# A shorter lag for transposes and value products, a second value buffer, and the order of two DMA groups, in a fused chain of three attentions, two MLPs and two memory fusions

## The chip, the cores and the metric

The kernel runs on one core of a Trainium2 chip. The core has TensorE (PE), VectorE (DVE), ScalarE (ACT), GpSimd (POOL) and SyncE (SP), each with an instruction queue of its own; they meet at semaphores. PE writes to PSUM, eight banks of 128 x 512 f32. The metric is the device time of one execution in microseconds (us). Every run lists the granted TensorE clock as a share of 2.4 GHz; its two levels are 1.0 (2.4 GHz) and 0.5 (1.2 GHz).

## What is computed

Input x is (16, 128, 256): 16 batches of 128 tokens of 256 features; the context is (16, 128, 128). Layer 0 is self-attention with two experts chosen per token, cross-attention on the context, and a gated MLP; layer 1 is attention on the context with a key mask (here media attention) and an MLP with GELU; layers 2 and 3 fuse in the context as a memory. The change touches the three attentions. Layer 0, cut:

```python
x = rms_norm(hidden_states, ln_in_w)
mixed = jnp.where(vm, x @ v_qkv, x @ l_qkv)
q, k, v = ... 16 heads of 16
q, k = apply_rotary(q, k, position_ids, l)
ctx = sdpa(q, k, v, causal=True)
attn_out = jnp.where(vm, ctx @ v_dense, ctx @ l_dense)
hidden_states = residual + attn_out
ci = rms_norm(hidden_states, ln_post_cross_w)
cctx = sdpa(ci @ cq_w, encoder_outputs @ ck, encoder_outputs @ cv, causal=False)   # 16 heads of 8
hidden_states = hidden_states + cctx @ cdense_w
```

Media attention is the same without rotation, with 16 heads of 64, a key mask, and a gated sum into x.

## The kernel before

**Tiling.** Four groups (GROUPS) of four batches (GROUP, 512 tokens, GT columns). x stays in SBUF, features on partitions. Each attention runs over quads: four heads (QUAD) of one batch. A group has 16 quads (QUADS), an attention 64.

**The pipeline over quads** is the class Attention. Its four methods give each engine a loop over steps n. In step n
- PE does the scores of quad n (line 410), the value products of quad n - VALUE (line 424), and the transposes of quad n - TURN (line 436). Scores wait for the mask (or, without one, the exponentials) of quad n - 2, as their PSUM pair holds two quads.
- DVE masks quad n and takes row maxima (line 479; in cross-attention one reduction, line 485), takes the reciprocal of the sums of quad n - 1 (line 492), takes finished value products out of PSUM (post), and copies the transposes of quad n - TURN to SBUF (line 504).
- ACT does the four exponentials of quad n (line 453), POOL multiplies quad n - 1 by its reciprocals (line 463).

TURN is 3 and VALUE 5. The buffers follow: p holds TURN + 1 quads, pt holds VALUE - TURN + together quads. In media attention together is 2: scores and value products are done for two quads at once, in every second step.

**Work between the steps.** Each method calls between(n, slot) up to three times a step. around() splits n into group g and step at = 0 to 15, and puts in it work of the next group (front), of the group before (back), and of the own group (own). So the order of each engine is written out by hand in tables of (at, slot). In self-attention the front of group g + 1 is, on PE, mean (the squares' mean, step 2), project (q and k, steps 6 to 9) and values (steps 12 and 14, two batches each); back is output of group g - 1 (two products in step 5, slots 1 and 2), which needs all of `mixed`, the write of post (line 653). take_values copies a batch's values from PSUM into val: batch 0 on DVE in step 13, batch 1 on ACT in step 13, batch 2 on ACT in step 1 of the own group, batch 3 on DVE in step 5 of the own group. val is one buffer: a batch's values may only be overwritten when the value products of the group before have read them.

**PSUM banks 6 and 7** are shared by mean, project, values and output, and each user waits until the one before has been taken out.

**Stacks.** q and k go into the scores as three bfloat16 parts. ACT and DVE split them (class Split; `parts`), and SP's queue moves each part with DMAs of 128 KB into a stack of rows (stack_rows, line 550): 24 a group in self-attention, 12 in cross-attention. At the end of step 15 PE waits for the whole stack of the next group.

**SP's queue in cross-attention** issues for group 0 the context, then load_weights(eng, 2), three transfers of 1408 KB for the MLP two stages on, and then the 12 stack DMAs.

**Lines that the profile names.** 281 and 279 root, 295 mean, 319 scaling, 351 plain products, 653 `mixed`, 769 and 771 take_values on ACT and DVE, 777 the sum into x, 837 POOL's masked, 1481 the post of media attention, 306 its centring.

## Time and profile before

| | us |
|---|---|
| three timed runs | 1293.45, 1303.57, 1298.2 |
| median | 1298.2 |
| the profiled execution | 1314.09 |
| its span | 1312.3 |
| PE busy | 1075.6 (82%) |
| DVE busy | 700.2 (53%) |
| ACT busy | 618.4 (47%) |
| POOL busy | 340.0 (26%) |

The profile is one execution, and slower than the timed ones; its mean granted clock was 0.895. A busy share is a mean over stages with different limits. Self-attention lies from about 56 to 310 us of the span, cross-attention from 348 to 524, the expert MLP to 764, media attention to 1060; behind it stand the second MLP and the fusions. A wait is put down to the semaphore that came last; "issue" marks one for which the profile shows no releaser.

### The profile page before, as it was taken

Reading aid. Unit: us, or ns where it says so; the run is one execution under the profiler, and the core shown is the slowest. Engines: PE = TensorE matmul, PEld = TensorE weight load, DVE = VectorE, ACT = ScalarE, POOL = GpSimd, SP = SyncE. Lnnn points to the kernel's source line nnn. Section 1 sums busy time; section 2 is a strip of 40 time slices with the busy share of each in tenths; the row PEclk is TensorE's granted clock in tenths of the full one; section 3 lists DMA queues with packets and bytes.
Section 4 is the critical chain, followed back from the end, with each engine's and each line's share of the span. In section 5 each row is a group of like instructions: output and inputs, shape, how many; then the busy total and the mean of one; then the engine's idle time right before and its main releaser. Section 6 shows DMA issues by size and latency. Waiting matters only on the chain. (4 is left out here: it accounts for less than half of the span.)

```text
span 1312.3 us, 18537 instructions
## 1 busy us (share of the span) xinstructions
PE 1075.6 (82%) x5792; PEld 678.9 (52%) x5792; DVE 700.2 (53%) x2071; ACT 618.4 (47%) x2044; POOL 340.0 (26%) x279
## 2 busy tenths in 40 slices
PE   3577778777288999799999889898998888886885
PEld 1335344543154455578888335454545546675663
DVE  3457484765366676666453245636546624442664
ACT  1336263453365675634432255524435445533775
POOL 3033333234133344810110122312314230003210
PEclk9888898889567566999999899999999989888998
DMA  5203030302421010200000200000000000001001
GB/s 189 97 2 96 0 97 1 97 1 74 122 57 39 19 49 1 97 1 0 0 0 1 73 9 1 9 1 9 0 1 1 1 20 1 0 0 52 1 16 49
DMA packets 32743, 42.27 MB, mean 32 GB/s; under 512 B 2576, under 2 KB 27792, under 8 KB 32528
## 3 DMA queue, kind: packets, MB, share of 16 engines
q1 hardware_dynamic: 31808, 40.38, 9.6%
q8 instruction: 42, 0.69, 0.2%
q10 hardware_dynamic: 848, 0.83, 0.2%
q14 instruction: 45, 0.37, 0.1%
HBM read 20.23 MB, written 2.10 MB: 17 GB/s over the span
## 5 line engine op out<-in xcount | busy, mean ns | idle before, releaser
L463 POOL TENSOR_TENSOR p<-p,recip 128x512 f32<-128x512 f32 x192 | 209.0, 1089 | 534.1 <-DVE recip L492 534.1
L453 ACT ACTIVATE p<-masked,nmax 128x128 f32<-128x128 f32 x512 | 198.7, 389 | 241.2 <-DVE nmax L479 240.1
L504 DVE COPY pt<-pair 128x512 f32<-128x512 f32 x192 | 130.8, 682 | 150.5 <-PE pair L436 150.3
L436 PE MATMUL pair<-ident,p 128*128 128x128 f32 x768 | 143.3, 320 | 1.2 <-POOL p L463 0.4
L358 PE MATMUL pair<-hid_part,w_part 128*128 128x512 f32 x456 | 121.3, 407 | 11.3 <-DVE hid_part L1782 10.4
L436 PEld LDWEIGHTS pair<-ident,p 128*128 128x128 f32 x768 | 98.3, 160 | 58.7 <-issue 48.0
L453 ACT ACTIVATE p<-pair,nmax 128x128 f32<-128x128 f32 x256 | 90.7, 374 | 78.4 <-DVE nmax L485 74.5
L358 PE MATMUL pair<-xe,w_part 128*128 128x512 f32 x480 | 117.9, 396 | 3.4 <-DVE hid L1275 2.2
L424 PE MATMUL pair<-pt,val 128*32 128x128 f32 (+1 forms) x1536 | 101.1, 317 | 13.3 <-DVE pt L504 13.2
L358 PEld LDWEIGHTS pair<-hid_part,w_part 128*128 128x128 f32 x456 | 89.4, 197 | 32.3 <-issue 13.3
L358 PEld LDWEIGHTS pair<-xe,w_part 128*128 128x128 f32 x480 | 91.0, 190 | 24.8 <-DVE hid L1275 3.1
L453 ACT ACTIVATION_READ_ACCUMULATOR p<-masked,nmax 128x1 f32 x512 | 95.7, 187 | 0.0
L424 PEld LDWEIGHTS pair<-pt,val 128*32 128x32 f32 (+1 forms) x1536 | 50.4, 126 | 71.2 <-issue 48.5
L351 PE MATMUL pair<-norm_xn,weights_b 128*128 128x512 f32 x144 | 71.9, 639 | 8.5 <-DVE norm_xn L319 4.4
L479 DVE CUSTOM_DVE_ANT_0 masked<-pair,bias_row 128x128 f32<-128x128 f32 x256 | 58.8, 286 | 34.7 <-PE pair L410 34.6
L351 PE MATMUL pair<-xe,weights_a 128*128 128x512 f32 x128 | 61.3, 626 | 19.4 <-DVE rot_s L744 6.2
L358 PE MATMUL pair<-xn_part,w_part 128*128 128x512 f32 x240 | 65.2, 415 | 11.5 <-ACT w_part L1739 6.0
L479 DVE CUSTOM_DVE_ANT_0 masked<-pair,causal 128x128 f32<-128x128 f32 x256 | 58.5, 284 | 21.1 <-PE pair L410 21.1
L295 PE MATMUL pair<-norm_sq,mean_w 128*128 128x512 f32 x56 | 39.2, 803 | 35.3 <-DVE norm_sq L301 21.2
L2142 POOL TENSOR_TENSOR x_part<-x_t,x_part 128x1024 fp32r<-128x1024 f32 x8 | 18.8, 2354 | 173.0 <-ACT x_part L2055 173.0
L358 PEld LDWEIGHTS pair<-xn_part,w_part 128*128 128x128 f32 x240 | 47.4, 198 | 26.0 <-issue 16.0
L1534 PE MATMUL pair<-q,weights_b 128*128 128x512 f32 x128 | 57.8, 598 | 0.8 <-DVE q L1481 0.8
(199 smaller groups left out, 1737.7 us busy)
## 6 DMA issues: line engine op xcount, KB each, us to landing
weights_b<-parts SPq DMA_DIRECT2D x36, 128.0 KB
stack<-parts SPq DMA_DIRECT2D x36, 128.0 KB
q_stack<-parts SPq DMA_DIRECT2D x24, 128.0 KB
k_stack<-parts SPq DMA_DIRECT2D x24, 128.0 KB
weights_a<-parts SPq DMA_DIRECT2D x24, 128.0 KB
context<-in_ctx SPq DMA_DIRECT2D x8, 256.0 KB, 3.3
weights_a<-in_w SPq DMA_DIRECT2D x2, 1024.0 KB, 6.9
out_x<-x_t SPq DMA_DIRECT2D x4, 512.0 KB, 3.1
```

The source lines that it names most:

```text
L295: mm = eng.matmul(self.square_bank, mean_w[:], self.sq[:, c, :], start=c == 0, stop=c == chunks - 1)
L351: mm = eng.matmul(to, w, x, start=n == 0, stop=n == len(factors) - 1)
L358: mm = eng.matmul(to, w, x, start=start and n == 0, stop=stop and n == len(passes) - 1)
L424: mm = eng.matmul(self.place(bank[4 + u % 2], k, h), self.value(g, b, q, h), self.pt[:, k % self.depth, h, :], start=self.first(q), stop=True,
L436: mm = eng.transpose(t_pair[:, m % 2, h * SEQ:(h + 1) * SEQ], self.p[:, m % (TURN + 1), h, :], ident[:])
L453: e = eng.activation(self.p[:, n % (TURN + 1), h, :], src, ACT.Exp, bias=self.nmax[:, n % 2, h:h + 1], scale=scale, accum_out=self.sums[:, ...
L463: eng.tensor_tensor(self.p[:, m % (TURN + 1)], self.p[:, m % (TURN + 1)], self.recip[:, m % (TURN + 1)].unsqueeze(2).to_broadcast([P, QUAD ...
L479: eng.tensor_tensor_reduce(out=self.masked[:, n % 2, h, :], in0=s_pair[:, n % 2, h * SEQ:(h + 1) * SEQ], in1=self.mask(g, b), scale=-1.0, ...
L504: eng.tensor_copy(self.pt[:, m % self.depth].rearrange("p h k -> p (h k)"), t_pair[:, m % 2, :]).then_inc(s["pt_ready"].sem, 1)
L1534: mm = eng.matmul(bank[6 + m], w_o1[:, t, m * P:(m + 1) * P], q[g % 2][:, t, :], start=t == 0, stop=t == TILES - 1)
L2142: eng.tensor_tensor(x_parts[1][:], x(u), x_parts[0][:].bitcast(F32), ALU.subtract)\
```

## The change

- TURN goes from 3 to 2 and VALUE from 5 to 4, in all three attentions. p shrinks from four quads to three; pt keeps its three (in media attention four).
- In self-attention val becomes two buffers, by the group's parity: the old one, and for odd groups the last 1024 columns of weights_b and rest_mask, both unused then. POOL clears them too.
- values takes one batch a step, in steps 11 to 14; take_values follows in steps 12 and 14 on DVE and 13 and 15 on ACT. The own tables are gone, but for a wait of PE.
- output stands in steps 4 and 5, slot 0, one product each, and the sums into x in slot 0 of steps 5 and 6.
- In cross-attention load_weights(eng, 2) is issued behind the stacks of group 0.

```diff
-TURN, VALUE = 3, 5
+TURN, VALUE = 2, 4
...
-            val = sb("val", [P, GROUP, HEADS // QUAD, QUAD, TILE], F32, own)
+            val_even = sb("val", [P, GROUP, HEADS // QUAD, QUAD, TILE], F32, own)
+            half_val = GROUP * HEADS * TILE // 2
+            val_odd = [weights_b[:, weights_b.shape[1] - half_val:], rest_mask[:].bitcast(F32)]
...
-                return b in (1, 2)
-
-            def values(eng, g, first):
-                if first == 0:
-                    eng.wait_ge(s["rot_part"].sem, s["rot_part"].upto(g, 8))
-                for b in (first, first + 1):
-                    if first:
-                        out_of = s["v_out_a"] if on_act(b) else s["v_out_d"]
-                        eng.wait_ge(out_of.sem, out_of.upto(g, 1))
...
+                return b % 2 == 1
+
+            def values(eng, g, b):
+                if b < 2:
+                    eng.wait_ge(s["rot_part"].sem, s["rot_part"].upto(g, 6 + 2 * b))
+                else:
+                    out_of = s["v_out_a"] if on_act(b) else s["v_out_d"]
+                    eng.wait_ge(out_of.sem, out_of.upto(g, 1))
...
-                    elif at in (12, 14):
-                        values(eng, g, at - 12)
+                    elif 11 <= at < 15:
+                        values(eng, g, at - 11)
                 elif (at, slot) == (15, 2):
                     eng.wait_ge(s["stacked"].sem, s["stacked"].upto(g, 4 * SLOTS))
-                    for out_of in (s["v_out_a"], s["v_out_d"]):
-                        eng.wait_ge(out_of.sem, out_of.upto(g, 1))
...
-                if (at, slot) == (8, 0):
+                if (at, slot) == (3, 0):
...
-                if at == 5 and slot > 0:
-                    output(eng, g, slot - 1)
+                if at in (4, 5) and slot == 0:
+                    output(eng, g, at - 4)
...
-                if g:
-                    att.wait(eng, "ctx_ready", QUADS * (g - 1) + HEADS // QUAD * (b + 1))
+                if g >= 2:
+                    att.wait(eng, "ctx_ready", QUADS * (g - 1))
...
-                if at in (5, 6) and slot == 2:
+                if at in (5, 6) and slot == 0:
                     add(eng, g, at - 5)
...
-                    step(eng.memset(val[:], 0.0))
+                    for some in [val_even[:]] + val_odd:
+                        step(eng.memset(some, 0.0))
...
-                        if g == 0:
-                            load_weights(eng, 2)
                         if g >= 2:
                             att.wait(eng, "scores_ready", QUADS * (g - 1))
                         for part in range(3):
                             split.part_there(eng, g, 0, part)
                             for i in range(2):
                                 stack_rows(eng, stack[g % 2][i], split.parts[0][:, :, i, :], i, part, 0, SLOTS)
+                        if g == 0:
+                            load_weights(eng, 2)
```

Three places in the order of the engines' instructions. First PE in self-attention, second group, steps 4 to 6: scores read the stacks (weights_b, weights_a), value products read pt, transposes read ident, the output products read `mixed`, project reads xe. Before:

```order
L410 MATMUL pair<-weights_b,weights_a 128x128 x4
L424 MATMUL pair<-pt,val 32x128 x4
L351 MATMUL pair<-mixed,weights_a 128x512 x4
L436 MATMUL pair<-ident,p 128x128 x4
L351 MATMUL pair<-mixed,weights_a 128x512 x4
L410 MATMUL pair<-weights_b,weights_a 128x128 x4
L351 MATMUL pair<-xe,weights_a 128x512 x4
```

In the changed kernel the same place begins one step earlier:

```order
L410 MATMUL pair<-weights_b,weights_a 128x128 x4
L351 MATMUL pair<-mixed,weights_a 128x512 x4
L424 MATMUL pair<-pt,weights_b 32x128 x4
L436 MATMUL pair<-ident,p 128x128 x4
L410 MATMUL pair<-weights_b,weights_a 128x128 x4
L351 MATMUL pair<-mixed,weights_a 128x512 x4
L424 MATMUL pair<-pt,weights_b 32x128 x4
L436 MATMUL pair<-ident,p 128x128 x4
L410 MATMUL pair<-weights_b,weights_a 128x128 x4
L351 MATMUL pair<-xe,weights_a 128x512 x4
```

The two output products stood in one step around its transposes; now each stands alone behind a step's scores, and a whole quad's work lies between them.

Second, SP's queue at the start of cross-attention (in_gate, in_up, in_down are the weights of load_weights(eng, 2)), as a difference:

```order
+L550 DMA stack<-parts 8x16x512 x12
 L213 DMA weights_a<-in_gate 128x2x1408
 L213 DMA weights_a<-in_up 128x2x1408
 L213 DMA weights_a<-in_down 128x11x256
-L550 DMA stack<-parts 8x16x512 x12
```

The twelve stack DMAs moved ahead of the three weight transfers; the context of group 1 now follows the weights at once.

Third, PE in media attention around step 0 of the third group (k,q are its scores, x_t,mean_w the mean for the next group). Before:

```order
L436 MATMUL pair<-ident,p 128x128 x8
L410 MATMUL pair<-k,q 128x128 x8
L286 MATMUL pair<-x_t,mean_w 128x512 x2
L424 MATMUL pair<-pt,val 64x128 x8
L436 MATMUL pair<-ident,p 128x128 x8
L410 MATMUL pair<-k,q 128x128 x8
```

In the changed kernel:

```order
L436 MATMUL pair<-ident,p 128x128 x4
L424 MATMUL pair<-pt,val 64x128 x8
L436 MATMUL pair<-ident,p 128x128 x4
L410 MATMUL pair<-k,q 128x128 x8
L286 MATMUL pair<-x_t,mean_w 128x512 x2
L436 MATMUL pair<-ident,p 128x128 x4
L424 MATMUL pair<-pt,val 64x128 x8
L436 MATMUL pair<-ident,p 128x128 x4
L410 MATMUL pair<-k,q 128x128 x8
```

The value products of a pair moved from the even step, right behind the scores, into the odd step, between the transposes of two quads; on DVE the post that follows them moves with them behind the second mask of the pair.

## Rows read from the trace of the kernel before

**Rows 1.** Head of the page: span and instructions.
```profile
span 1312.3 us, 18537 instructions
```

**Rows 2.** Stretches: length, busy (count) per engine, PEclk, DMA share, GB/s.
```profile
192.10:263.10 71.00, 54.45 (x340) 31.24 (x338) 44.11 (x195) 32.63 (x141) 23.31 (x19) 0.90 0.15 45
...
310.00:348.50 38.50, 13.47 (x36) 6.14 (x37) 5.97 (x10) 3.31 (x4) 7.29 (x3) 0.72 0.52 167
348.50:524.30 175.80, 154.24 (x1083) 83.46 (x1080) 117.53 (x243) 111.57 (x536) 67.78 (x64) 0.64 0.12 31
```

**Rows 3.** Waits, PE, 56:310: us in total, times, longest.
```profile
PE pair L295 <- ACT val L769: 10.7, 4, 3.2
PE pair L351 <- ACT val L769: 10.5, 3, 3.5
PE pair L351 <- issue: 9.3, 3, 3.1
```

**Rows 4.** Timeline, PE, third group: start, length, what [idle before <-releaser].
```profile
191.09 0.40 PE L410 MATMUL pair<-k_stack,q_stack 96*128 96x128 bf16 x4
...
197.03 1.70 PE L295 MATMUL pair<-norm_sq,mean_w 128*128 128x512 f32 x2 [3.21 <-ACT val L769]
...
208.28 5.07 PE L351 MATMUL pair<-mixed,weights_a 128*128 128x512 f32 x8 [3.09 <-issue]
...
262.20 0.40 PE L410 MATMUL pair<-weights_b,weights_a 96*128 96x128 bf16 x4
```

**Rows 5.** SyncE's queue, stacks of group 3; then a stretch behind them.
```profile
238.83 9.03 SPq L550 DMA_DIRECT2D weights_a<-parts  x12
...
261.00:262.40 1.40, 1.31 (x20) 0.78 (x16) 1.40 (x8) 0.43 (x3) 0.00 (x0) 1.00 0.03 10
```

**Rows 6.** Timeline, DVE, third group, steps 3 to 5.
```profile
201.93 2.17 DVE L319 SCALAR_TENSOR_TENSOR norm_xn<-x_t,scales,norm_rstd 128x512 f32<-128x512 f32 x2
...
205.55 0.72 DVE L653 TENSOR_TENSOR mixed<-pair,expert 128x256 f32<-128x256 f32 x2
...
207.72 0.45 DVE L771 COPY val<-pair 128x128 f32<-128x128 f32 x2
```

**Rows 7.** Timeline, self-attention, two quads with nothing else in them.
```profile
297.04 0.28 DVE L479 CUSTOM_DVE_ANT_0 masked<-pair,causal 128x128 f32<-128x128 f32 x1
...
297.88 0.17 DVE L492 RECIPROCAL recip<-sums 128x4 f32<-128x4 f32 x1
...
298.13 1.04 POOL L463 TENSOR_TENSOR p<-p,recip 128x512 f32<-128x512 f32 x1 [0.47 <-DVE recip L492]
...
298.54 0.28 DVE L479 CUSTOM_DVE_ANT_0 masked<-pair,causal 128x128 f32<-128x128 f32 x1
...
299.22 0.66 PE L436 MATMUL pair<-ident,p 128*128 128x128 f32 x4
```

**Rows 8.** Cross-attention: SP issues of groups 0 and 1, wait of PE, a stretch.
```profile
326.31 11.45 SPq L550 DMA_DIRECT2D stack<-parts  x12
...
371.23 1.92 SPq L550 DMA_DIRECT2D stack<-parts  x3
...
347.91 1.03 PE L410 MATMUL pair<-stack 48*128 48x128 bf16 x8 [21.51 <-DMA stack<-parts]
...
386.00:388.00 2.00, 2.00 (x17) 1.16 (x16) 1.21 (x4) 1.42 (x9) 1.23 (x2) 0.50 0.00 0
```

**Rows 9.** Media attention: the main wait of PE; DVE in a step zero.
```profile
PE pair L410 <- DVE nmax L479: 21.1, 11, 2.6
...
912.44 0.69 DVE L1481 COPY q<-pair 128x512 f32<-128x512 f32 x1 [1.99 <-PE pair L424]
...
913.64 1.28 DVE L306 TENSOR_TENSOR norm_xn<-x_t,pair 128x512 f32<-128x512 f32 x2
```

**Rows 10.** POOL: line 463, ns min/median/max; its wait in the set-up.
```profile
L463 POOL TENSOR_TENSOR p<-p,recip x64: 1037/1040/1931, 58.8 to 306.1; 128x512 f32<-128x512 f32 x64
...
POOL mixed L602 <- DVE p L881: 18.4, 1, 18.4
```

More of the change, by code:

```diff
@@ L631, in self_attention, with val @@
             k_stack = [sb("k_stack", [SLOTS * HD0, HEADS, GT], BF16, own)[:], spare_b]
-            val = sb("val", [P, GROUP, HEADS // QUAD, QUAD, TILE], F32, own)
+            val_even = sb("val", [P, GROUP, HEADS // QUAD, QUAD, TILE], F32, own)
+            half_val = GROUP * HEADS * TILE // 2
+            val_odd = [weights_b[:, weights_b.shape[1] - half_val:], rest_mask[:].bitcast(F32)]
+            def val(g, b):
+                if g % 2 == 0:
+                    return val_even[:, b]
+                of = val_odd[b // (GROUP // 2)].rearrange("p (b q i n) -> p b q i n", b=GROUP // 2, q=HEADS // QUAD, i=QUAD)
+                return of[:, b % (GROUP // 2)]
             mixed = sb("mixed", [P, 2, FC, GT], F32, own)
@@ L639, in self_attention @@
             s["setup_d"].block(11, 1)
-            s["setup_p"].block(8, 1)
+            s["setup_p"].block(10, 1)
             s["setup_a"].block(1, 1)
@@ L663, in place @@
                 return to[h * TILE:(h + 1) * TILE, chunk * SEQ:(chunk + 1) * SEQ]
-            att = Attention(own, score, lambda g, b: causal[:], lambda g, b, q, h: val[:, b, q, h, :], HEADS // QUAD, place,
+            att = Attention(own, score, lambda g, b: causal[:], lambda g, b, q, h: val(g, b)[:, q, h, :], HEADS // QUAD, place,
                             lambda q: q % 2 == 0, post, spread_head)
@@ L684, in on_act @@
             def on_act(b):
-                return b in (1, 2)
-            def values(eng, g, first):
-                if first == 0:
-                    eng.wait_ge(s["rot_part"].sem, s["rot_part"].upto(g, 8))
-                for b in (first, first + 1):
-                    if first:
-                        out_of = s["v_out_a"] if on_act(b) else s["v_out_d"]
-                        eng.wait_ge(out_of.sem, out_of.upto(g, 1))
-                    product(eng, bank[7 if on_act(b) else 6][:, 0:DIM], [(xe[:, e, c, b * SEQ:(b + 1) * SEQ], w_v[:, e, c, :])
-                                                             for e in range(2) for c in range(FC)])\
-                        .then_inc(s["v_ready"].sem, 1)
+                return b % 2 == 1
[5 more added lines that the diff above has]
+                    eng.wait_ge(out_of.sem, out_of.upto(g, 1))
+                product(eng, bank[6 + b % 2][:, 0:DIM], [(xe[:, e, c, b * SEQ:(b + 1) * SEQ], w_v[:, e, c, :])
+                                                         for e in range(2) for c in range(FC)])\
+                    .then_inc(s["v_ready"].sem, 1)
             def mean(eng, g, of=norm, group=None):
@@ L760, in take_values @@
                 eng.wait_ge(s["v_ready"].sem, s["v_ready"].upto(g, b + 1))
-                if g:
-                    att.wait(eng, "ctx_ready", QUADS * (g - 1) + HEADS // QUAD * (b + 1))
-                else:
-                    eng.wait_ge(s["setup_p"].sem, s["setup_p"].upto(0, 4))
-                src = bank[7 if on_act(b) else 6][:, 0:DIM].rearrange("p (c i s d) -> p s c i d", c=FC, i=QUAD, s=2)
+                if g >= 2:
+                    att.wait(eng, "ctx_ready", QUADS * (g - 1))
+                else:
+                    eng.wait_ge(s["setup_p"].sem, s["setup_p"].upto(0, 6))
+                src = bank[6 + b % 2][:, 0:DIM].rearrange("p (c i s d) -> p s c i d", c=FC, i=QUAD, s=2)
                 for half in range(2):
-                    to = val[:, b, half::2, :, half * HD0:(half + 1) * HD0]
+                    to = val(g, b)[:, half::2, :, half * HD0:(half + 1) * HD0]
                     if on_act(b):
@@ L794, in dve_front @@
                     split.low(eng, g, (at - 11) // 2)
-                elif (at, slot) == (13, 2):
-                    take_values(eng, g, 0)
-            def dve_own(eng, g, at, slot):
-                if (at, slot) == (5, 0):
-                    take_values(eng, g, 3)
+                elif at in (12, 14) and slot == 0:
+                    take_values(eng, g, at - 12)
             def dve_back(eng, g, at, slot):
-                if at in (5, 6) and slot == 2:
+                if at in (5, 6) and slot == 0:
                     add(eng, g, at - 5)
@@ L945, in _ @@
                     first_front(eng, act_front, start=AFTER_NORM)
-                    att.scalar(eng, around(act_front, None, act_beyond, act_own))
+                    att.scalar(eng, around(act_front, None, act_beyond))
                 @block.vector
@@ L962, in _ @@
                     came(eng, "masks_in")
-                    att.vector(eng, around(dve_front, dve_back, dve_beyond, dve_own))
+                    att.vector(eng, around(dve_front, dve_back, dve_beyond))
                     for m in range(FC):
```

7 lines of the change are left out of this document (2 added, 5 removed).

## The prediction

> **What bounds the kernel now.** The profiled run took 1314.1 us around a span of 1312.3 [rows 1]; the three timed runs have a median of 1298.2, 1.2% less. All terms below are in the profiled run's time and are taken off the median unchanged, which errs by about 0.3 us. One per cent is 13 us, about what a measurement of this kernel can tell from no change.
>
> I read the stretches first. The change touches three of the six stages, and TensorE is busy for very different shares of them. A self-attention group with its follower's front work lasts 71.0 us with 54.5 busy; 38.5 us between self- and cross-attention hold 13.5; in cross-attention TensorE is busy for 154 of 176 us at a mean granted clock of 0.64, so mostly at the lower of its two levels (1.2 of 2.4 GHz) [rows 2]. The profile's engine shares would hide this.
>
> Next the waits of TensorE in self-attention, grouped by who ended them: the mean product waits 10.7 us for value copies on ScalarE, the value products 10.5 us for the same copies, the output products 9.3 us marked issue [rows 3]. The third shows no releaser by name; the timeline names it. The output starts at 208.28 [rows 4], and the last thing that its wait lists cover, the copy of value tile 3, ran from 207.72 for 0.45, to 208.17 [rows 6]. In cross-attention there is one large wait: 21.5 us for the stacks' DMA [rows 8]. In media attention the scores wait 21.1 us in 11 places for the mask on VectorE [rows 9].
>
> **Self-attention, what is removed.** A group has 16 quads, so 16 steps. The value copies of tiles 2 and 3 move from steps 1 and 5 of the next group to steps 14 and 15 of the front, and a second buffer lets them. That frees the mean product (wait 3.21 us at 197.03) [rows 4] and the output, which may now stand in steps 4 and 5 instead of step 5.
>
> But another limit stands behind this. The 24 stack DMAs of the following group start at 238.83, and the group's first scores at 262.20, 23.4 us later [rows 4, 5]; from 261.0 on the DMA share is 0.03 [rows 5], so the last landed just then. TensorE arrives with the landing now. What is saved between the first stack issue and the end of the group, above all the 10.5 us before the second pair of value products [rows 3], is therefore lost again at the stack wait. Only the head, from a group's first scores to its first stack issue (191.09 to 238.83, 47.7 us), can shrink.
>
> Head, old: scores to output 208.28 - 191.09 = 17.2, output to stack issue 30.5 [rows 4, 5]. Head, new: the output waits for VectorE's last `mixed` write, now in step 3. A quad without extra work takes VectorE 298.54 - 297.04 = 1.50 [rows 7]; I take 1.6 for the longer chain below. Three such quads, the squares' sum (0.7, as one 128x512 operation of VectorE), the mask and reciprocal of step 3 (1.0), the scaling 2.17 and `mixed` 0.72 [rows 6] make 9.4; with the first scores 9.8. The scaling also waits for square, mean and root, which ScalarE does between exponentials; for that I take 1.2, so 11.0. The bounds are 9.8 and 17.2. The new place of that wait, step 4, has a value product, transposes and the next scores queued behind it on TensorE; VectorE wants none of them before its `mixed` write is done, so it loses nothing by them. Since the output stands a step earlier, one more quad of TensorE work (about 1.2 us: scores 0.40, transposes 0.66 [rows 4, 7] and a value product, overlapped) falls behind it. Head: 11.0 + 1.2 + 30.5 = 42.7, 5.0 less. The 5.07 us of the first output product [rows 4] stay, because TensorE still idles about 3 us before it and I give the clock no gain. The second group saves 4.8 by the same working (its mean waited less), the last 17.2 - 0.7 - 11.0 - 1.2 = 4.3, the first about 0.7. Together 14.8; the stretch of 5 us waiting at the stacks leaves the clock low at a group's start, for which I take off 1.2.
>
> **The shorter lag, what it costs.** In a quad with nothing else, mask to reciprocal takes 0.84, POOL starts 0.25 later and takes 1.04, and the transposes start 0.05 after it: 2.18 from mask to transposes, and 0.66 more until the copy can run [rows 7]. With a lag of two that copy stands in the next quad's turn on VectorE. So the masks of quads n-1 and n+1 are 2.18 + 0.70 + 0.58 (the copy, to the next mask) = 3.46 apart, 1.73 a quad instead of 1.50. With a lag of three the same loop spans three quads and binds nothing. The loop matters only where VectorE and TensorE have nothing else: about ten quads at the end of the last group, of which each fourth, with `mixed`, hides it. Cost 1.1. Everywhere else a product of 3.6 us or the stacks cover it. If the cover went, 64 quads x 0.23 would cost 15 us; from below the cost can be nothing. Self-attention: 14.8 - 1.2 - 1.1 = 12.5 us.
>
> A row shows the weak point of this: line 463 on POOL takes 1.04 us in the middle and up to 1.93 [rows 10], and with the shorter lag less of that is hidden. The Trainium skill, SBUF — State Buffer (Who interferes with whom), says why: a VectorE instruction with two SBUF inputs and a GpSimd one that reads SBUF exclude each other for a whole instruction. By the page every quad whose normalisation meets such an instruction would be late by its full length. By the rows 13 of 64 are longer than 1.2 us, by 0.35 to 0.89, and they stand in steps where TensorE has 3.6 us products in front of the transposes; so the sum takes nothing, and the rest is rival C.
>
> The two added POOL clears (2 x 1024 columns; the old one of 2048 stays) stand before a wait of 18.4 us of POOL [rows 10] and cost nothing; without that cover about 2 us.
>
> **Cross-attention.** The stacks were issued from 326.31, behind three weight transfers, and TensorE, idle for 21.51 us, started on them at 347.91 [rows 8]. In the second group, with nothing in front of them, the first issue is at 371.23 and the DMA share is 0 from 386.0 [rows 8]: at most 14.8 us to the landing. I take 14.1, since a context load of the next group also ends there: 326.3 + 14.1 = 340.4 against 347.9, 7.5 us saved. The least is 0 (if the stacks' own rate sets the end), the most 21.5. The weights move behind them and are not wanted before the expert stage, over 150 us later; the context of group 1 stands behind them and has then some 2 us of slack.
>
> The quads themselves neither gain nor lose: 64 of them take 175.8 us [rows 2], 2.75 each, well over the loop's 1.73, and TensorE fills them at its low clock.
>
> **Media attention.** Value products and the copies that follow them (`q`, line 1481) come in pairs of quads: by the new lag in odd instead of even steps. In even steps the copy stood between the two masks that the next scores wait for. In a step zero it waited 1.99 us for TensorE and took 0.69 before the centring at 913.64 [rows 9]; now the centring waits for one set of transposes alone, about 1.0 us less, three times. In a quiet pair the chain is 0.45 shorter (the 0.69 copy gone, the transposes' wait for POOL in its place), six times, and 0.9 in each of three group ends. Sum 3.0 + 2.7 + 2.7 = 8.4; I take 8.0. Bounds 0 and the 21.1 of all these waits.
>
> **Sum.** 12.5 + 7.5 + 8.0 = 28.0 us; 1314.1 becomes 1286.1, and the median 1298.2 - 28.0 = **1270.2**.
>
> **Rivals.** (A) The waits only move. The heads and the media pairs give nothing, since the lag of two waits for POOL wherever a wait went; the weights' 7.5 remain: about 1291. For it: the 0.23 a quad above. Against it: most quads hold a long product.
> (B) Slower: the loop through POOL binds in all 192 quads. It decides from 28.0 / 192 = 0.15 us a quad on; at the 0.23 of a quiet quad it costs 44 and the time is 1298.2 - 28.0 + 44 = 1314. Against it: a cross-attention quad takes 2.75 anyway, and in media attention the projections fill the steps.
> (C) POOL's normalisations get longer where VectorE reads two tiles. If each of the 13 long ones delays the nearer transposes by 0.9, the difference of 1.93 and 1.04 [rows 10], 12 us go: 1282.
> (D) More: TensorE stays at the upper level, the value waits do not return at the stacks, and the pairs gain fully: half of 10.5, 5 from the clock, 8 more from media attention: about 1252.
>
> **Chances.** Forecast 0.60, A 0.17, B 0.05, C 0.05, D 0.13. Faster by over 1% (below 1285.2): forecast, D and C, 0.78; within 1%: A, 0.17; slower: 0.05. The range 1252 to 1291 takes in A, C and D and leaves B out, with what lies beyond A and D; the forecast's own is 1263 to 1279.
>
> **What would show it.** Stack wait at the start of cross-attention near 14 us, first cross scores 7 to 8 us sooner after the stack issue; no wait of the mean or of the value products for line 769; in self-attention a new wait of the scores for stack DMAs, 3 to 6 us in the groups 1 to 3; output some 11 us behind a group's first scores; drained quads 1.7 apart; in media attention the waits for the mask down from 21.1 to about 13. I am wrong if the transposes wait for POOL in more than twenty quads, or if the stacks of cross-attention still land 20 us after their first issue.

## The result, and the profile after

| | before | after |
|---|---|---|
| median of 20 runs each | 1308.69 us (1293.45 to 1319.47) | 1297.09 us (1285.61 to 1306.62) |
| ratio | | 0.9949, 95% interval 0.9927 to 0.9971 |
| the profiled execution | 1314.09 us | 1298.71 us |
| its span | 1312.3 us | 1296.9 us |

The change makes the kernel 0.5% faster, about 6.7 us of 1300. The ratio leaves out runs more than 1.5% above the fastest of their kernel, 9 of 20 before (the profiled execution of before is such a one) and 2 of 20 after; so the medians lie further apart, 11.6 us. Forecast were 28 us and 1270.2; the time is 6 us above the range and near rival A's 1291. The three runs shown of before (median 1298.2) lay low in a wide spread: of the 26.9 us between 1270.2 and 1297.1, 10.5 come from that starting value and 16.4 from the change by medians. The starting value is no part of the mechanism, so changes are compared below.

The head of the page of the changed kernel, for [rows 1]:

```profile
span 1296.9 us, 18541 instructions
```

The stages, each from its first TensorE instruction to the first of the next, in us; "before again" is the kernel before in a second profiled execution (e9 below). Where two figures stand with a plus, they are the idle and the busy time of TensorE. The last two columns are the changed kernel less the first and less the second profile of before:

| stage | before | before again | after | forecast change | less before | less before again |
|---|---|---|---|---|---|---|
| up to self-attention | 55.7 | 56.1 | 57.2 | 0 | +1.5 | +1.1 |
| self-attention | 66.1 + 198.5 = 264.5 | 65.7 + 199.7 = 265.4 | 54.8 + 202.8 = 257.6 | -12.5 | -7.0 | -7.8 |
| entry of cross-attention | 27.6 | 27.4 | 21.4 | -7.5 | -6.2 | -6.0 |
| cross-attention | 184.2 | 180.7 | 182.8 | 0 | -1.3 | +2.1 |
| expert MLP and entry of media attention | 231.7 | 231.1 | 229.3 | 0 | -2.4 | -1.8 |
| media attention | 296.7 | 296.2 | 296.7 | -8.0 | 0.0 | +0.5 |
| the rest | 251.9 | 246.9 | 252.0 | 0 | +0.1 | +5.1 |
| span | 1312.3 | 1303.7 | 1296.9 | -28.0 | -15.4 | -6.8 |

Two of three terms came, one of them in part, and media attention gave nothing. The two profiles of before differ by 8.6 us with the same code, mostly behind media attention and in cross-attention. Against the second one the span is 6.8 us shorter, as the ratio has it, but by two gains that sum to 13.8 and by stages without a forecast change that came out longer; one profile of each cannot tell a stage's gain to better than some 5 us.

The waits of TensorE in self-attention (56:310) in the changed kernel, for [rows 3]: total, times, longest.

```profile
PE pair L436 <- POOL p L463: 15.9, 17, 1.8
PE pair L351 <- DVE mixed L662: 10.3, 4, 3.3
PE pair L410 <- DMA k_stack<-parts: 10.2, 2, 6.7
PE pair L410 <- DMA weights_b<-parts: 6.2, 2, 3.4
...
PE pair L351 <- DVE val L777: 1.9, 1, 1.9
...
PE pair L351 <- DVE weights_b L777: 3.9, 2, 1.9
...
PE pair L295 <- DVE norm_sq L301: 2.8, 2, 2.5
```

The waits for line 769 are gone. In their place stand transposes that wait 15.9 us in 17 places for GpSimd, an output that still waits 10.3 us in four, now for `mixed`, and scores that wait for stacks; 6.7 of the first DMA row is the start of the first group, as before. So besides it the stacks cost 3.5 and 6.2 us, where before only one wait of 2.3 stood between groups.

One row of before that is not among [rows 3] belongs beside these, the value products (line 424) waiting for the copies of transposes; before, then after:

```profile
PE pair L424 <- DVE pt L504: 10.9, 13, 2.3
```

```profile
PE pair L424 <- DVE pt L504: 0.7, 2, 0.4
```

It was the largest sum of waits of TensorE in self-attention in that profile (9.4 us in e9), and it went as the waits of the transposes for GpSimd came. Over the whole span the transposes wait for line 463 in 45 places (36.6 us: 17 in self-attention, 22 in cross-attention, 6 in media attention), where before it was one place and 0.4 us.

SyncE's queue, then the waiting first scores of cross-attention, for [rows 8]:

```profile
320.41 7.85 SPq L550 DMA_DIRECT2D stack<-parts  x12
328.31 0.48 SPq L213 DMA_DIRECT2D weights_a<-in_gate  x1
...
336.18 1.03 PE L410 MATMUL pair<-stack 48*128 48x128 bf16 x8 [15.66 <-DMA stack<-parts]
```

First issue to first scores: 15.8 us where 14.1 was forecast; the wait is 15.66 where it was 21.51.

The waits in media attention (748.3:1045), for [rows 9]:

```profile
PE pair L410 <- DVE nmax L479: 8.7, 8, 2.4
PE pair L436 <- POOL p L463: 4.2, 6, 0.8
PE pair L351 <- DVE val L1571: 3.5, 6, 0.6
...
PE pair L295 <- ACT norm_sq L261: 2.6, 3, 0.9
PE pair L351 <- DVE weights_a L1571: 2.3, 4, 0.6
PE pair L351 <- DVE q L1571: 1.9, 3, 0.6
```

The waits for the mask fell from 21.1 to 8.7 us, more than the forecast of 13, and the stage is as long as it was.

### The profile page after: what moved, and what is told of

It reads as the page before. It is cut to its first block and busy times, and to the rows that moved or that the text cites. A ratio compares the mean times of both kernels' runs of the same rounds, so it can differ in the third digit from the quotient of the medians.

```text
span 1296.9 us, 18541 instructions
## 1 busy us (share of the span) xinstructions
PE 1076.1 (83%) x5792; PEld 677.1 (52%) x5792; DVE 702.3 (54%) x2071; ACT 619.4 (48%) x2044; POOL 340.1 (26%) x281
## 5 line engine op out<-in xcount | busy, mean ns | idle before, releaser
L436 PE MATMUL pair<-ident,p 128*128 128x128 f32 x768 | 144.6, 319 | 36.7 <-POOL p L463 36.6
L358 PEld LDWEIGHTS pair<-xe,w_part 128*128 128x128 f32 x480 | 89.9, 188 | 23.9 <-DVE hid L1274 3.2
L424 PE MATMUL pair<-pt,val 128*32 128x128 f32 (+1 forms) x1280 | 84.3, 314 | 1.5 <-DVE pt L504 1.5
L424 PEld LDWEIGHTS pair<-pt,val 128*32 128x32 f32 (+1 forms) x1280 | 44.0, 126 | 50.1 <-issue 41.8
L479 DVE CUSTOM_DVE_ANT_0 masked<-pair,causal 128x128 f32<-128x128 f32 x256 | 58.5, 284 | 15.4 <-PE pair L410 15.4
L1260 ACT ACTIVATE hid_part<-hid 128x512 fp32r<-128x512 f32 x44 | 27.8, 632 | 67.7 <-DVE hid L1274 49.5
```

Of the source, the lines that this page charges most:

```text
L358: mm = eng.matmul(to, w, x, start=start and n == 0, stop=stop and n == len(passes) - 1)
L424: mm = eng.matmul(self.place(bank[4 + u % 2], k, h), self.value(g, b, q, h), self.pt[:, k % self.depth, h, :], start=self.first(q), stop=True,
L436: mm = eng.transpose(t_pair[:, m % 2, h * SEQ:(h + 1) * SEQ], self.p[:, m % (TURN + 1), h, :], ident[:])
L479: eng.tensor_tensor_reduce(out=self.masked[:, n % 2, h, :], in0=s_pair[:, n % 2, h * SEQ:(h + 1) * SEQ], in1=self.mask(g, b), scale=-1.0, ...
L1260: eng.activation(hid_parts[0][:, t % 3], hid[:, t % 2], ACT.Copy).then_inc(s["high_ready"].sem, 1)
```

## The experiments

Each run stands with its edit, what was expected, and what came. Medians beside a ratio are of 6 to 12 runs; the kernel before had medians of 1306.7 to 1312.5 beside them. Lengths of stages are cut as in the table above.

**e9, before again.** No edit.

> The kernel before, unchanged, profiled and timed once more beside the others. It measures how far two profiled executions of one program differ in self- and cross-attention. Expected if the order of work decides: TensorE's idle time in self-attention (64 to 66 us) within 2 us of the first profile of before, its busy time up to 5 us apart by the granted clock (198.5 us in the first profile), media attention within 0.1 us. If instead idle time itself differs by 5 us or more between executions, stage differences of that size between kernels mean nothing.

Median 1305.38, ratio 1.0007 (0.9950 to 1.0064). Idle time in self-attention 65.7 us against 66.1, busy time 199.7 against 198.5, as expected; media attention 296.15 against 296.66, half a us apart where a tenth was expected. The rest behind media attention took 246.9 instead of 251.9 us with the same code. A stage's length alone tells little below 5 us; its idle time tells more. Two executions are few for that; the table of self-attention in the next section has more.

**e2, the lag alone**, in the kernel before.

```diff
-TURN, VALUE = 3, 5
+TURN, VALUE = 2, 4
```

> The kernel before with TURN, VALUE = 2, 4 and nothing else. Theory (a shorter lag only moves waits, and costs a little where nothing covers the loop through GpSimd): media attention 296.7 us as before, with the scores' waits for the mask down from 21 to about 7 and as much more in front of transposes, the mean and the projections; self-attention 1 to 3 us longer, since steps 6 to 15 of its last group go from 15.5 to 17.3 us; ratio 1.001 to 1.003. Rival (the lag is where the 7 us of self-attention came from): self-attention 4 to 7 us shorter, ratio 0.995. Third reading, that of the prediction: media attention 8 us shorter, ratio 0.994.

Median 1315.71, ratio 1.0070 (1.0030 to 1.0109): slower, by more than expected. Media attention 296.67, as in theory 1. Self-attention 270.5: 64.8 idle and 205.8 busy. The waits of TensorE in it (55:310):

```profile
PE pair L436 <- POOL p L463: 22.4, 19, 2.3
PE pair L351 <- issue: 10.7, 4, 3.7
PE pair L410 <- DMA k_stack<-parts: 7.4, 2, 6.2
PE pair L295 <- ACT val L769: 6.3, 4, 3.2
PE pair L351 <- ACT val L769: 5.3, 3, 1.8
```

The lag took 4.4 us from the mean's wait and 5.2 from that of the values' projections (line 351), and put 22.4 in front of transposes. Against the first profile of before idle time is 1.3 us lower and busy time 7.3 higher at a lower clock. The lag by itself is a loss in the timed runs; that it is one through the clock rests on this one trace. And media attention, with the whole new lag and nothing else, gained nothing.

**e3, everything but the lag**, in the changed kernel.

```diff
-TURN, VALUE = 2, 4
+TURN, VALUE = 3, 5
...
-                if at in (4, 5) and slot == 0:
-                    output(eng, g, at - 4)
+                if at in (5, 6) and slot == 0:
+                    output(eng, g, at - 5)
...
-                if at in (5, 6) and slot == 0:
-                    add(eng, g, at - 5)
+                if at in (6, 7) and slot == 0:
+                    add(eng, g, at - 6)
```

> The changed kernel with TURN, VALUE = 3, 5 again, and the output products one step later (steps 5 and 6, the sums in 6 and 7), since the last value product of a group comes a step later; second value buffer, value steps and the order of the weights stay. Theory (the gain is the buffer's and the weights'): self-attention within 2 us of the changed kernel's 257.6 (the last group gains 1.7 in its drained quads, the output gives up to 1.5 a group back), media 296.7, ratio to before as the changed kernel, 0.993 to 0.997. Rival (the shorter lag is needed for the gain): self-attention back to 262 or more, ratio 0.998 or more.

Median 1298.56, ratio 0.9948 (0.9910 to 0.9987): practically the changed kernel's own ratio. So the second buffer, the spread products and the order of the weights are enough for the gain in the timed runs, which the lag does not raise by anything that can be measured. Self-attention is 261.1, between what the theory and the rival had, 57.4 of it idle, 2.6 more than in the changed kernel. No run has the second buffer alone. Media attention came out at 299.4 where 296.7 was expected; its groups one and two ran at a clock of 0.95 and 0.96, and the third took 79.3 as before.

**e1, the weights behind the stacks, alone**, in the kernel before.

```diff
-                        if g == 0:
-                            load_weights(eng, 2)
                         if g >= 2:
                             att.wait(eng, "scores_ready", QUADS * (g - 1))
...
+                        if g == 0:
+                            load_weights(eng, 2)
```

> The kernel before with one edit: in cross-attention the three weight transfers for the MLP are issued behind the twelve stack DMAs of group 0. Theory (the stacks queued behind 4.2 MB of weights): the stretch from the first product of the cross front to the first cross scores falls from 27.6 to about 21.4 us as in the changed kernel, the rest stays, ratio to before 0.995. Rival (the stretch shrank in the changed kernel because self-attention ended differently, or the stacks' own rate sets it): 27.6 stays, ratio 1.000. Second rival (the weights, now later, collide with the group behind them): the 6.2 us come back as a longer first cross group, 42.0 us becomes 45 or more.

The entry took 21.7 us, as the theory has it, and the first cross group did not grow (41.7). But the median is 1310.29, the ratio 1.0010 (0.9968 to 1.0052), where 0.995 was expected. In the profiled execution the shorter entry stands beside a self-attention of 268.0 us (265.4 in e9) and a rest of 251.9 (246.9 in e9), both with unchanged code.

**e10, the weights in front again**, in the changed kernel (the same lines, moved back).

> The changed kernel with the three weight transfers put ahead of the stacks of cross-attention again, the rest of the change kept. Theory 1 (the order is worth its stretch in the total): entry 21.4 back to 27.6 us, total 5 to 6 us above the changed kernel, ratio to before 0.999. Theory 2 (the 6 us are given back by a lower granted clock or a longer first cross group, as the sole edit gave no gain in the total): entry 27.6, but the total within 2 us of the changed kernel, ratio 0.994 to 0.996.

Entry 28.4 us, median 1303.82, ratio 1.0002 (0.9956 to 1.0048): 6.7 us above the changed kernel, theory 1, though the two intervals touch (the changed kernel's is 0.9927 to 0.9971). The shorter entry is in every trace with the weights behind the stacks (21.4 to 21.9 us, against 27.4 to 28.4 with them in front). In the total, this run points to a gain and e1 does not; what kept it out of e1's total stays open.

**e8, half of each stack's bytes**, third and fourth group.

```diff
-                eng.dma_start(stack[first + slot::step, :, :], parts[:, part])
+                eng.dma_start(stack[first + slot::step, :, 0:cols], parts[:, part, 0:cols])
...
-                                               half * SLOTS, 2 * SLOTS)
+                                               half * SLOTS, 2 * SLOTS, GT if g < 2 else GT // 2)
```

> The changed kernel with the self-attention stacks of the third and fourth group moved only by half their columns: as many DMAs, half the bytes; what is left out is half of these two groups' rows for the scores. It asks what sets the time from the first stack issue to a group's first scores (24.6 and 23.9 us for the third and fourth group, of which TensorE waits 3.5 and 2 to 4 us for the stacks). Theory A (bytes set it, the transfers lag behind the issues): 17.3 us of issues remain, the stretch falls to about 20 to 21 us, the wait for stacks goes, and each of the two groups is 3 to 4 us shorter. Theory B (the 0.65 us of each issue set it): the stretch falls by less than 1 us. Theory C (another wait stands right behind): the stack wait goes but values or value copies take its place, the groups stay within 1 us.

The changed kernel's waits in its third group (189.6:257.2), then this one's (186.8:254.5):

```profile
PE pair L410 <- DMA k_stack<-parts: 3.5, 1, 3.5
PE pair L351 <- DVE mixed L662: 3.1, 1, 3.1
PE pair L410 <- DMA weights_b<-parts: 2.8, 1, 2.8
```

```profile
PE pair L436 <- POOL p L463: 4.2, 4, 1.8
PE pair L351 <- DVE mixed L662: 3.1, 1, 3.1
PE pair L351 <- DVE weights_b L777: 1.9, 1, 1.9
PE pair L295 <- DVE norm_sq L301: 1.3, 1, 1.3
```

The stack waits go, and first issue to first scores falls from 24.6 to 20.4 and from 23.9 to 21.0 us (A): the bytes set the last 3 to 4 us of it, and the issues alone take 17. But the group behind does not use the early start: from first stack issue to the next first stack issue it is 67.1 us instead of 68.1. Its mask starts 1.8 us behind the scores instead of 0.65, and the output comes 14.1 us behind them instead of 11.9. So of 4.2 us, 0.9 is left, and self-attention as a whole takes 257.4 us instead of 257.6 (C). What stands behind the stacks is then the work up to `mixed` on VectorE; this is read from the two traces and was not tried apart. Median 1296.36, ratio 0.9931 (0.9884 to 0.9977).

**e6, both output products in one step**, in the changed kernel.

```diff
-                if at in (4, 5) and slot == 0:
-                    output(eng, g, at - 4)
+                if at == 4 and slot < 2:
+                    output(eng, g, slot)
...
-                if at in (5, 6) and slot == 0:
-                    add(eng, g, at - 5)
+                if at == 5 and slot < 2:
+                    add(eng, g, slot)
```

> The changed kernel with both output products of a group in step 4 (slots 0 and 1), with only a value product between them, and both sums into x in step 5. In the changed kernel a whole quad lies between them, and in the last group the mask of step 6 comes 12.9 us behind the start of the output instead of 9.5. Theory A (the quad between the products costs the last group its early output): that distance falls to about 11, the last group is 1.5 to 2 us shorter. Theory B (the low clock behind the wait costs it: the first output product took 6.6 us instead of 5.1): the distance stays within 0.5 us of 12.9 when the first product is as long. The total moves by less than the measurement can tell in both.

Median 1307.99, ratio 1.0046 (1.0004 to 1.0089): 11 us above the changed kernel, which neither theory had. In the last group the distance is 13.2 us with a first product of 5.4: A is wrong, and B does not cover it either. What costs is one step on, in the groups with a follower (138:150):

```profile
138.80 3.70 PE L351 MATMUL pair<-mixed,weights_a 128*128 128x512 f32 x8
142.34 0.60 PE L436 MATMUL pair<-ident,p 128*128 128x128 f32 x4
142.77 0.39 PE L410 MATMUL pair<-weights_b,weights_a 96*128 96x128 bf16 x4
...
147.90 2.90 PE L351 MATMUL pair<-xe,weights_a 128*128 128x512 f32 x3 [3.57 <-POOL xe L835]
```

The scores of step 5 stand behind the second output product, so mask, exponentials and GpSimd's multiplication of quad 4 come late; GpSimd's xe stands behind that multiplication in its queue, and the projection waits 3.57 us for xe, then runs at the low clock. It happens twice (3.6 each); these two groups are 6.1 and 4.1 us longer. The quad between the output products, which the prediction booked as a cost of 1.2 us, is what keeps this chain covered; the order of the chain is read from the trace.

**e7, media attention's mean later**, in the changed kernel.

```diff
-                elif (at, slot) == (2, 1):
+                elif (at, slot) == (3, 0):
                     norm.tensor(eng, g)
...
-                elif (at, slot) == (2, 0):
+                elif (at, slot) == (3, 0):
                     norm.inverse_root(eng, g)
```

> The changed kernel with media attention's second mean (the squares' mean) behind the transposes of step 2, in step 3, and ScalarE's root behind the exponentials of step 3. In the changed kernel the scores wait about 1 us less for the mask in step zero, but then the mean waits 0.9 us for the squares on ScalarE, and the media stage is as long as before (296.65 us). Theory 1 (the gain is given back at this mean because the squares' chain has a fixed length): the waits of the mean go (3.6 us in all), and media attention is 1 to 3 us shorter. Theory 2 (media attention is held by the chain projection to copy to projection through two PSUM banks, any gain ahead of it returns there): within 0.4 us of 296.65.

Each full media group is 0.45 us shorter (80.67 after 81.12), the stage 295.3: theory 1, at its low end. The waits of the mean for the squares on ScalarE are gone (2.6 us in three). Median 1291.16, ratio 0.9921 (0.9873 to 0.9969). The median is 6 us below the changed kernel's, but the intervals of the two ratios overlap; in the profiles 1.3 us are media attention's, and the rest its own code does not explain (self-attention 253.6, with the last group at a clock of 0.94 where it was 0.85; the rest behind media attention 247.0 where it was 252.0).

**e11 and e12, the two lags of media attention apart**, in the changed kernel. Attention takes both lags as arguments; media attention gets 2 and 5, or 3 and 4.

> The changed kernel with the value products of media attention at a lag of five again (transposes stay at two): value products and their copy return to the even steps, behind the scores. Both traces have 424 and 425 products in the third media group, at full clock: 79.3 us before, 81.1 after. Theory 1 (the place of the value products costs it): the group is near 79.5 us. Theory 2 (the transposes' lag costs it, since they wait for GpSimd): near 81 us. Theory 3 (only both together cost it): below 79.3.

> The changed kernel with the transposes of media attention at a lag of three again (value products stay at four). Theory 1 (the place of the value products costs the third media group its 1.8 us): near 81 us. Theory 2 (the transposes' lag costs it): near 79.5 us. In both, the waits of the scores for the mask in the whole stage tell which lag took them from 21 to about 9 us: if the value products' place did, they stay below 10 us here, otherwise they are back at 18 or more.

The third media group, all at full clock: length, then the engines' busy time, PE first. Before (3, 5), after (2, 4), e11 (2, 5), e12 (3, 4):

```profile
908.26:987.55 79.29, 72.37 (x425) 39.66 (x425) 41.45 (x185) 35.27 (x145) 21.16 (x21) 1.00 0.00 1
```

```profile
895.40:976.52 81.12, 73.82 (x425) 39.55 (x425) 41.15 (x185) 35.00 (x144) 21.21 (x21) 1.00 0.00 1
```

```profile
891.80:971.07 79.27, 72.36 (x424) 39.66 (x425) 41.43 (x185) 34.99 (x144) 21.20 (x21) 1.00 0.00 1
```

```profile
900.81:982.86 82.05, 73.96 (x426) 39.52 (x425) 41.25 (x185) 35.12 (x145) 21.18 (x22) 1.00 0.00 1
```

Theory 1 in both. With the value products at five the group takes 79.3 us, whatever the transposes do; at four, 81.1 or 82.1. TensorE's busy time goes with it, 72.4 and 73.8 to 74.0. In e11 the scores wait 17.6 us for the mask in the whole stage, in e12 3.8. But e12 has a new wait besides:

```profile
PE pair L425 <- DVE pt L505: 15.7, 16, 1.7
```

With lags of 3 and 4 the value products follow the copies of transposes by one step, and `pt` holds three quads instead of four; 2.4 us of this wait lie in the third group. So e12's 82.05 and part of its missing waits for the mask are not the place of the value products alone. e11 against the changed kernel is the cleaner comparison; its `pt` holds five quads instead of four, and no new wait shows. In the stage as a whole e11 is not shorter (297.6; one group at a clock of 0.96, and a drain a step longer), e12 is 301.7. One execution each, 1298.11 and 1307.53.

**e13, the scaling behind `mixed`**, on top of e7.

```diff
-                elif (at, slot) == (3, 0):
+                elif (at, slot) == (3, 1):
                     if g:
...
                     norm.scaled(eng, g)
```

The same swap was made for next_norm.scaled in the last group of cross-attention (line 1139). The table for the last group of self-attention (dve_beyond, line 855) still has (3, 0), so there the scaling stays in front.

> The kernel of the run with media attention's mean later, and in self-attention VectorE's scaling (2 x 1.1 us) behind the write of `mixed` in step 3 instead of in front of it. TensorE waits 3.1 us for `mixed` at the output in each of three groups, and then runs the first product at the low clock (5.4 to 6.6 us instead of 3.7). Theory A (the wait is VectorE's order alone): the wait falls to about 1 us, the output comes 2 us sooner, and each of three groups is 2 to 4 us shorter; total 1280 to 1286 us, ratio to before 0.980 to 0.988. Theory B (GpSimd's xe, which reads what the scaling writes, or the stack DMAs take up the gain): the wait falls, but a wait of the projection for xe or a longer stack wait takes its place; self-attention within 2 us of 253.6 to 257.6, total 1289 to 1293.

Median 1283.97, ratio 0.9859 (0.9823 to 0.9894): theory A in the groups that the swap reached, and the lowest median of all runs. The output of the third group, in the changed kernel and here:

```profile
201.48 5.40 PE L351 MATMUL pair<-mixed,weights_a 128*128 128x512 f32 x8 [3.07 <-DVE mixed L662]
```

```profile
194.40 3.70 PE L351 MATMUL pair<-mixed,weights_a 128*128 128x512 f32 x8 [0.96 <-DVE mixed L662]
```

The wait falls from 3.07 to 0.96 and the product behind it, at full clock, from 5.40 to 3.70 us. Groups two and three are 63.6 and 63.2 us, 4.1 and 4.2 less than in e7. In the last group, which the swap did not reach, the wait stayed at 3.31 us and its product at 6.78. VectorE's order in e13, third group, then last:

```profile
193.62 0.72 DVE L662 TENSOR_TENSOR mixed<-pair,expert 128x256 f32<-128x256 f32 x2
194.26 1.77 DVE L319 SCALAR_TENSOR_TENSOR norm_xn<-x_t,scales,norm_rstd 128x512 f32<-128x512 f32 x2
```

```profile
256.36 2.26 DVE L319 SCALAR_TENSOR_TENSOR norm_xn<-x_t,scales,norm_rstd 128x512 f32<-128x512 f32 x2
258.54 0.74 DVE L662 TENSOR_TENSOR mixed<-pair,expert 128x256 f32<-128x256 f32 x2
```

So one execution holds both orders, and the long wait stands only where the scaling is in front. Self-attention as a whole is 248.7 us after 253.6 in e7; the last group came out 2.8 longer than there, at a clock of 0.88 after 0.94.

**e14, e13 with media lags 2 and 5.**

> The kernel with the scaling behind `mixed` and the later mean, and in media attention the value products at a lag of five again. Theory 1 (the place of the value products costs 1.4 to 1.8 us in each full media group, as the run with lags 2 and 5 showed): the third media group falls from 80.7 to 79.3 us, the stage from 295.3 to 292 to 294, total 1281 to 1283 us, ratio to before 0.982 to 0.985. Rival (the drain at the end of the stage, one step longer, gives it back): the third group 79.3, the stage 295 or more, total 1284 or more.

Median 1284.19, ratio 0.9869 (0.9809 to 0.9928): no gain over e13. The second group took 79.8, the drain 71.1 instead of 68.4, the stage 295.5: the rival. Its third group was not the 79.3 that both had, but 81.1 at a clock of 0.98.

## Why the prediction was wrong

Forecast were 28.0 us. The largest step that failed is the 8.0 of media attention, which measured 0.0. Self-attention fell short by 2.4 us of 12.5 over all traces, the entry of cross-attention by 1.4 of 7.5.

**Entry of cross-attention: right.** 6.2 us against 7.5. The mis-sized part is the stretch from issue to scores, 15.8 us where I took 14.1. In the total, e10 points to 6.7; e1 does not show it.

**Self-attention: right in its mechanism, short in its size.** Five traces run the changed kernel's code in this stage and three that of before, so the stage can be judged by more than one pair:

| self-attention | length | idle | busy |
|---|---|---|---|
| before | 264.5 | 66.1 | 198.5 |
| e9 | 265.4 | 65.7 | 199.7 |
| e1 | 268.0 | 64.2 | 203.8 |
| mean of these | 266.0 | 65.3 | 200.7 |
| after | 257.6 | 54.8 | 202.8 |
| e7 | 253.6 | 55.5 | 198.1 |
| e10 | 252.4 | 55.4 | 196.9 |
| e11 | 255.9 | 54.3 | 201.6 |
| e12 | 260.4 | 55.8 | 204.6 |
| mean of these | 255.9 | 55.2 | 200.8 |

The stage is 10.1 us shorter by the means, and all of it is idle time: the same code repeats its idle time within 2 us, and its busy time spreads over 5 to 8 us with the granted clock around the same mean. So "I give the clock no gain" held; the 4.3 us that TensorE was busy longer in the first pair of profiles are chance, and of the 1.2 us taken off for a low clock the means show nothing. An example of the chance is the first output product of the last group, in the changed kernel and in e10:

```profile
268.33 6.62 PE L351 MATMUL pair<-mixed,weights_a 128*128 128x512 f32 x8 [3.31 <-DVE mixed L662]
```

```profile
269.78 3.70 PE L351 MATMUL pair<-mixed,weights_a 128*128 128x512 f32 x8 [3.31 <-DVE mixed L662]
```

The same instructions behind the same wait ran at full clock in e10. From the output to the entry of cross-attention that is 41.0 us in e10 and in e7, 43.7 in e11, 46.4 in the changed kernel and in e12, and 41.6 to 42.9 in the three traces of before.

The mis-sized terms are those of the first three groups. By the means the first is 0.7 us longer (forecast 0.7 shorter), the second and third 3.4 and 3.5 shorter (4.8 and 5.0), the last 3.9 shorter (3.2, with the drained quads off). In the third group of the changed kernel the head took 43.5 us instead of 42.7, since the output came 11.9 us behind the scores instead of 11.0 and the next stack issue 31.6 behind it (31.7), and from the issue to the next scores it took 23.9 instead of the 23.4 of before. New stack waits of 2.8 to 3.5 us a group came (3 to 6). The nine drained quads from step 6 to 15 of the last group took 15.5 us in all traces of before, and 16.4 (e10, e7) to 17.4 (e11) in those of the changed code, a cost of 0.9 to 1.9 us (1.1).

What the lag does was read too narrowly. [rows 3] leave out the largest sum, 10.9 us of the value products for the transposes' copies, which the change ended. I held that outside the drained quads "a product of 3.6 us or the stacks cover it". The transposes wait 15.9 us in self-attention all the same, and my own sign of being wrong, transposes waiting for POOL in more than twenty quads, came: 45 places. That the stage still gained means that these waits took the place of others, 10.9 us of them those above. Under the order of before the lag is a loss, 0.7% in e2. e6 shows how thin the cover is.

**Media attention: wrong.** The step that failed books the waits for the mask as time. The waits fell by more than I had (21.1 to 8.7 us; a step zero from scores to scores went from 7.7 to 6.5 us in the third group), and the stage did not move: 296.2 to 296.7 us in the three traces of before, 296.7 to 296.8 in the four with lags of 2 and 4 that leave it otherwise alone (the changed kernel, e10, e6, e8), and 296.7 in e2. In the third group, which all these traces show at full clock with the same length to 0.02 us (79.3 and 81.1), two things took the waits back, neither in my sum. The mean waits for ScalarE's squares (0.9) and projections for their banks' copies (2.9 instead of 1.0, with the copies of x the same), so that idle time is 7.3 us instead of 6.9. And the same 425 instructions keep TensorE busy 1.45 us longer, 73.82 against 72.37. e11 shows that it goes with the place of the value products: with them back in the even steps, 72.36. Why they cost more in the odd step is not shown; there they stand alone between two transposes. Over the four groups the stage changes by +2.4, +0.2, +1.8 and -4.4 us; the first holds 19 instructions more and the last 20 fewer, as work moves a step ahead. The sum is 0.0.

**What stays open.** The terms by all traces are 10.1 + 6.1 + 0, some 16 us. The medians moved by 11.6 and the ratio says 6.7. The stages without a forecast change vary by as much between executions (the last one 246.6 to 252.0 us in traces of either kernel), so where the difference lies is not shown.

**Rivals.** A came closest in time, by luck: it expected self-attention to give nothing and media attention to be stopped by GpSimd's lag of two; in fact self-attention gave 7 to 10 us and the value products' place stopped media attention, and part of A's nearness is the low starting value. B did not occur as a whole. C: line 463 took 1.93 us at most again and 1.041 in the middle, and no lateness of C's size came with it. The Trainium skill, SBUF — State Buffer (Who interferes with whom), has it that a VectorE instruction with two SBUF inputs contends with a GpSimd one that reads SBUF. The trace agrees as far as it goes: 9 of the 64 multiplications in self-attention are longer than 1.2 us (13 before), and the one at 198.75 us, 1.46 long, lies on the scaling at 198.59. D's clock went both ways.

## What to carry over

A wait that ends is worth what the engine then does: read what stands next in its queue, for the second wait there and for the products that the new order separates. List all the waits of a stage before choosing which to work on; the largest sum of self-attention was not in the rows. Before booking saved idle time as time, or a longer busy time as a cost, look at the same stretch in more than one execution; here idle time of the same code repeated within 2 us in self-attention, and busy time spread over 5 to 8. Where a long wait ends at a result on another engine (`mixed` on VectorE), look first at what stands ahead of that result in that engine's own queue: one swap of neighbours brought some 4 us in each of the two groups that it reached.

## What the runs showed of the hardware

The granted clock of the same code differs between executions: the last self-attention group had 1.00 in e10 and 0.85 in the changed kernel, 52.5 and 57.7 us. The stages behind media attention took 251.9 or 246.9 us in executions of the same program. In the five traces of the changed code in self-attention, 15 first output products stand behind 3.1 to 3.3 us of idle time; two ran wholly at full clock (3.70 us) and 13 did not (5.17 to 6.76). Behind 0.95 and 0.96 us of idle, in two groups each of e13 and e14, it took 3.70 each time. For the stacks, 24 DMAs of 128 KB take 24 to 25 us from first issue to use at a mean DMA share of 0.44, and 20 to 21 with half of the bytes at 0.30, with 17 us of issues in both: the transfers end behind the issues.
